# Filling TensorE's waits ahead of the first attention scores with products of a matrix of ones

## The chip, the cores and the metric

One core of a Trainium2 chip runs the whole kernel in one launch. The metric is the device time of the kernel in microseconds (us), the median of the runs shown. All times below are us unless ns is written.

## What is computed

One transformer layer with adaptive normalisation, 16 batches of 256 tokens with 128 features, all in 32 bit floats. Cut to what matters:

```
mod = (silu(c) @ wmod)  -> sa, ca, ga, sb, cb, gb          # c is 16 x 128
h = layernorm(x) * (1 + ca) + sa
x = x + ga * attention(h)      # 16 heads of 8 dimensions, 256 x 256 scores, softmax
h = layernorm(x) * (1 + cb) + sb
x = x + gb * ffn(h)            # a dense MLP and 6 experts (top 2), the experts' sum
                               # turned by expm(gens[0]) ... expm(gens[3]), mixed by a gate
```

The attention of one batch is `softmax(q k^T / sqrt(8)) v`, then a product with `wo`. The four matrix exponentials are made in the kernel: each generator is scaled down, a Taylor series of ten terms is summed by Horner's rule, and the result is squared up to sixteen times.

## The kernel before

**Stages.** The attention runs first, one batch (256 tokens, two tiles of 128) a step, then the feed-forward part in 8 blocks of 4 tiles. `iterations` (line 320) issues the attention's steps for every engine: steps -4, -3, -2, then `between`, then -1, 0, a hardware loop over twelve batches, and the last three batches. Each step has 16 slots, one for each head. In step b TensorE computes the row-wise scores of batch b+1 (`scores`, line 868, only to find the row maxima), the transposed scores of batch b (`scores_t`, line 874), the products with v (`pv`, line 778), and the preparation of batch b+3: it turns the normalised x (line 907), multiplies it by the q and k weights (line 917) and by the v weights (line 925). So steps -3, -2 and -1 prepare batches 0, 1 and 2, and step -1 is also the first with scores.

**Who waits for whom.** Every engine runs its own list in order and waits on semaphores. TensorE's list begins with a turn of the bias vectors (line 753), a turn of `silu(c)` (line 756), and the products that give the modulation (lines 760 to 764). ScalarE copies the turned c out of PSUM. VectorE then has `modulations` (lines 1125 to 1146), which TensorE's turn of the first x waits for (`mod_ok`, `bo_sum_ok`), and after it, in order, the statistics of batch 1 and the split of q and k of batch 0 into two parts (lines 348 and 350). SyncE waits for that split and issues eight loads that build the q and k stacks of the batch (line 382), which the first scores wait for. GpSimd fills constants and stacks (lines 432 to 516) and normalises x (lines 495 to 501).

**Between steps -2 and -1** TensorE sums the absolute generators with the matrix of ones (line 1017). VectorE makes of this the scale of each generator (lines 1159 to 1172). In step -1, slot 1, TensorE waits for the scaled generators (`gen_steps`) and turns them (line 983). The terms of the series (`horner`, line 828) follow in slots 4, 7, 10 and 13 of step -1 and in slots 0, 2, 4, 6, 8 and 10 of step 0; each needs VectorE's evacuation of the one before (`series`, line 1153). Slots 8, 10 and 12 of step -1 also turn the experts' second weights (line 991), slot 14 their bias (line 996).

**Row maxima.** VectorE reduces the scores of each head (line 1294); the scores alternate between two PSUM banks, so the scores of slot n wait for the maximum of slot n-2.

**The spare bank.** `st_bank[0]` takes the transposed scores of the even slots. Its first use is in step 0. `ones` is a matrix of 128 x 128 ones in SBUF that GpSimd fills at the start (line 433, the second step of `const_ok`).

Of the kernel before, what the change touches and what calls it, by code (L numbers as in the profile page):

```python
# [31 lines left out]
P = 128  # L32
# [58 lines left out]
def need(eng, sem, value):  # L91

    if not isinstance(value, int) or value > 0:
        eng.wait_ge(sem, value)
# [7 lines left out]
def build(nc, a, out):  # L102
    with ExitStack() as ctx:
        def sb(name, shape, dt=F32):
            return ctx.enter_context(nc.sbuf_tensor(name, shape, dt))

        def ps(name, shape):
            return ctx.enter_context(nc.psum_tensor(name, shape, F32))

        def sem(name):  # L110
            return ctx.enter_context(nc.semaphore(name))
# [7 lines left out]
        ones = sb("ones", [P, P])  # L119
# [119 lines left out]
        st_bank = [ps(f"st{i}", [P, 512]) for i in range(2)]  # L239
# [10 lines left out]
        const_ok, ffn_const, diag_steps, parts_zero, v_blocks_clear = (  # L250
            sem(n) for n in ("const_ok", "ffn_const", "diag_steps", "parts_zero", "v_blocks_clear"))
# [496 lines left out]

        @block.tensor
        def _(pe):  # L750
            pe.wait_ge(const_ok, 4)
            pe.wait_ge(vec_in, 16)
            pe.transpose(mx[:, 32:32 + NVEC], vec_rows[:], ident[0:NVEC, 0:NVEC])

            pe.wait_ge(c_steps, 3)
            pe.transpose(mx[:, 0:BATCH], c_silu[:], ident[0:BATCH, 0:BATCH]).then_inc(c_turned, 1)
            pe.wait_ge(c_t_ok, 1)
            pe.wait_ge(w_attn_in, 16)

# [7 lines left out]
            def pv(b, u, g):  # L767

                r, i = g // 2, g % 2
                if g == 0:  # L770
                    pe.wait_ge(v_ok, b + 1)
                if i == 0:

                    need(pe, oraw_ok, 2 * b - 1 + r)
                pe.wait_ge(exp_done, 16 * b + 4 * g + 4)
                for t in range(TPB):
                    for j in range(4):
                        last = pe.matmul(pv_bank[r][VW * j:VW * (j + 1), 0:SEQ], v_blocks[:, u, t, 8 * r + 2 * j + i, :],  # L778
                                         prob[:, (4 * g + j) % 8, SEQ * t:SEQ * (t + 1)],
                                         start=(i == 0 and t == 0), stop=(i == 1 and t == TPB - 1))  # L780
                last.then_inc(pv_done, 1)
# [21 lines left out]
            def max_transposes(b, r, bank):  # L803
                pe.wait_ge(max_split, 2 * b + r + 1)
                pe.transpose(bank[:, 0:P], max_tiles[:, r, :].bitcast(F32), ident[:]).then_inc(max_turned, 1)
# [54 lines left out]
            def step(b, f, u):  # L860
# [17 lines left out]
                for n in range(HEADS):  # L878
# [17 lines left out]
                    if n == SLOT["pv3"] and post:  # L896
                        pv(b - 1, ul, 3)
                    if n == SLOT["x_turn"] and pre:
                        pe.wait_ge(xhat_ok, b3 + 1)
                        if f == -3:  # L900
                            pe.wait_ge(mod_ok, 3)
                            pe.wait_ge(bo_sum_ok, 1)
                        need(pe, qk_ok, b3)
                        if f == 1:
                            pe.wait_ge(residual_ok, b)
                        for t in range(TPB):
                            last = pe.transpose(mx[:, P * t:P * (t + 1)], xhat[:, t, :], ident[:])  # L907
                        last.then_inc(x_turned, 1)
                    if n == SLOT["max_turn1"] and live:
# [2 lines left out]
                            pe.wait_ge(v_ok, b3)  # L912
                        max_transposes(b, 1, my)
                    if n == SLOT["qk"] and pre:
                        pe.wait_ge(h_ok, b3 + 1)
                        for i, w in enumerate(w_qk[ul % 2]):
                            last = pe.matmul(mx[:, SEQ * i:SEQ * (i + 1)], w, h_t[:], start=True, stop=True)  # L917
                        last.then_inc(qk_done, 1)
# [59 lines left out]
                        horner(SERIES_AT.index((f, n)))  # L978
                    if f == -1:
                        if n == 1:  # L980
                            pe.wait_ge(gen_steps, 8)
                            for g in range(NG):
                                last = pe.transpose(pv_bank[1][:, P * g:P * (g + 1)], gen[:, g, :], ident[:])
                            last.then_inc(gen_turned, 1)
                        if n == 8:
                            pe.wait_ge(w_ffn_in, 16)
                        if n in (8, 10, 12):
                            k = (n - 8) // 2
                            need(pe, ew2_t_ok, k)
                            for c in range(4):  # L990
                                last = pe.transpose(pv_bank[0][:, P * c:P * (c + 1)], ew2[:, 4 * k + c, :], ident[:])
                            last.then_inc(ew2_turned, 1)
                        if n == 14:
                            pe.wait_ge(ew2_t_ok, 3)
                            pe.wait_ge(eb2_in, 16)
                            pe.transpose(pv_bank[0][:, 0:EXPERTS], eb2[:], ident[0:EXPERTS, 0:EXPERTS]).then_inc(ew2_turned, 1)
# [17 lines left out]
            def between():  # L1014

                pe.wait_ge(gen_abs_ok, 1)
                pe.matmul(pv_bank[0][:], ones[:], gen_abs[:].rearrange("p g j -> p (g j)"), start=True, stop=True).then_inc(gen_sums_done, 1)

            iterations(pe, step, between)

            def m2(q, p, c):
# [475 lines left out]
```

## Time and profile before

| what | value |
|---|---|
| median of 3 runs | 540.59 us (540.43 to 540.59) |
| the profiled execution | 544.38 us |
| its span, first to last instruction | 542.7 us |
| TensorE matmul busy | 504.0 us, 93% of the span |
| TensorE weight load busy | 396.5 us, 73% |
| VectorE busy | 433.4 us, 80% |
| ScalarE busy | 313.6 us, 58% |
| GpSimd busy | 217.7 us, 40% |
| mean granted TensorE clock | 0.965 |

Busy is the time in which the engine had an instruction of its own in work. A granted clock of 1.00 is TensorE's upper level, 2.4 GHz, and 0.50 its lower, 1.2 GHz. The span leaves out 1.7 us of the profiled execution's time that lies before the first and after the last instruction. The matmul's busy time counts from the start of an instruction to its modelled end, so that the distance from one start to the next is the better measure of what an instruction costs; the chain of work gives this distance. A 32 bit product appears as two matmul records.

### The profile page before, as it was taken

The numbers are of one execution on the slowest core, as the hardware profiler recorded it, in microseconds if no ns is written. First come the engines' busy times: TensorE is split into PE (matmuls) and PEld (weight loads), VectorE is DVE, ScalarE is ACT, GpSimd is POOL, SyncE is SP. The second block draws the span as 40 slices with busy tenths as digits, with TensorE's granted clock in tenths as the row PEclk, the third lists the DMA queues.
The fourth block names the chain that finished last, engine by engine and source line by source line (L and its number), as shares of the span: only waits on it lengthen the run. The fifth ranks groups of instructions, "written<-read, shape, count | busy, mean of one in ns | idle before, by whom it ended". The sixth has DMA issues, their size and how long they took to land.

```text
span 542.7 us, 13749 instructions
## 1 busy us (share of the span) xinstructions
PE 504.0 (93%) x4259; PEld 396.5 (73%) x4259; DVE 433.4 (80%) x1203; ACT 313.6 (58%) x647; POOL 217.7 (40%) x335
## 2 busy tenths in 40 slices
PE   2489999999999999999999999999999999999993
PEld 1357766676666676666666789989898989898992
DVE  7755888888888888888897369798989888888754
ACT  1121567778877778777875545555555555555441
POOL 7751254443344433334243042525343433435222
PEclk9866999999999999999997999999999999999997
DMA  7730333322233333333202000101101020101000
GB/s 223 252 92 2 89 81 72 92 70 73 72 88 89 89 89 86 83 88 72 59 14 62 0 1 1 40 10 26 26 16 32 0 48 0 48 0 29 1 21 19
DMA packets 33654, 30.66 MB, mean 56 GB/s; under 512 B 3223, under 2 KB 32452, under 8 KB 33492
## 3 DMA queue, kind: packets, MB, share of 16 engines
q1 hardware_dynamic: 33620, 30.23, 20.5%
q8 instruction: 18, 0.29, 0.2%
q14 instruction: 16, 0.13, 0.1%
HBM read 10.78 MB, written 2.14 MB: 24 GB/s over the span
## 4 chain that ended last, share of the span: by engine, by line
PE 75%; DVE 11%; POOL 5%; issue 3%; ACT 3%; DMA 1%; SPq 0%; DVEq 0%; ACTq 0%; POOLq 0%
PE smax L868 16%; PE pv L778 11%; PE st L1034 11%; PE smax L1060 10%; PE mx L917 3%; PE pv L1034 3%; PE pv L828 3%; PE pv L817 2%; PE my L925 2%; PE st L874 2%; DVE row_max L1294 2%; POOL h L478 2%; DVE st L1210 1%; DVE nb L1222 1%; POOL h L480 1%
## 5 line engine op out<-in xcount | busy, mean ns | idle before, releaser
L1294 DVE TENSOR_REDUCE row_max<-smax 128x2 f32<-128x512 f32 x256 | 165.3, 684 | 30.4 <-PE smax L868 29.9
L652 ACT ACTIVATE prob<-st 128x512 f32<-128x512 f32 x256 | 140.2, 589 | 54.8 <-PE st L874 54.1
L722 ACT ACTIVATE prob<-smax,vec_cols 128x512 f32<-128x512 f32 x128 | 87.7, 685 | 93.7 <-PE smax L1060 93.2
L1060 PE MATMUL smax<-stacks 128*128 128x512 f32 x384 | 119.7, 420 | 0.0
L1034 PEld LDWEIGHTS st<-ew_rot,prob 128*128 128x128 f32 x768 | 99.8, 191 | 15.6 <-ACT prob L722 7.8
L868 PE MATMUL smax<-stacks 60*128 60x256 f32 x512 | 104.9, 318 | 2.8 <-DVE row_max L1294 2.1
L1034 PE MATMUL st<-ew_rot,prob 128*128 128x128 f32 x768 | 101.8, 275 | 4.8 <-ACT prob L722 4.8
L868 PEld LDWEIGHTS smax<-stacks 60*128 60x128 f32 x512 | 73.3, 190 | 44.0 <-DVE row_max L1294 21.8
L874 PE MATMUL st<-stacks 62*128 62x256 f32 x512 | 102.8, 314 | 0.8 <-ACT prob L652 0.8
L874 PEld LDWEIGHTS st<-stacks 62*128 62x128 f32 x512 | 71.4, 186 | 2.8 <-ACT prob L652 1.2
L778 PE MATMUL pv<-prob,v_blocks 128*32 128x256 f32 x1024 | 69.2, 388 | 0.0
L1060 PEld LDWEIGHTS smax<-stacks 128*128 128x128 f32 x384 | 63.5, 190 | 6.0
L1363 DVE SCALAR_TENSOR_TENSOR v_blocks<-st,w_gate,v_blocks 128x128 f32<-128x128 f32 x192 | 53.9, 341 | 11.9 <-PE st L1034 11.4
L778 PEld LDWEIGHTS pv<-prob,v_blocks 128*32 128x32 f32 x1024 | 26.9, 110 | 20.2 <-issue 0.8
L462 POOL TENSOR_SCALAR ve<-mv 128x4 f32<-128x4 f32 x16 | 3.7, 229 | 85.9 <-DVE mv L1215 85.9
L547 POOL TENSOR_TENSOR wo_gated<-w_attn,gate_b 128x128 f32<-128x128 f32 x16 | 7.3, 457 | 73.0 <-PE mx L800 57.6
L1034 PEld LDWEIGHTS pv<-w_ffn,prob 128*128 128x128 f32 x256 | 33.5, 191 | 2.7
L1034 PE MATMUL pv<-w_ffn,prob 128*128 128x128 f32 x256 | 33.7, 274 | 0.0
L495 POOL TENSOR_SCALAR var_eps<-mv 128x2 f32<-128x2 f32 x17 | 3.7, 220 | 63.6 <-DVE mv L1313 63.5
L917 PE MATMUL mx<-h_t,w_attn 128*128 128x256 f32 x64 | 20.8, 454 | 1.3 <-ACT h_t L657 1.3
L657 ACT ACTIVATE h_t<-mx,mod_t 128x256 f32<-128x256 f32 x16 | 9.0, 564 | 22.2 <-PE mx L907 22.2
L570 POOL TENSOR_TENSOR rot<-v_blocks,prob 128x512 f32<-128x512 f32 x8 | 11.0, 1370 | 25.4 <-DVE v_blocks L1363 25.4
(215 smaller groups left out, 795.2 us busy)
## 6 DMA issues: line engine op xcount, KB each, us to landing
stacks<-qk_parts SPq DMA_DIRECT2D x128, 128.0 KB, 2.5
w_ffn<-in_w_ffn SPq DMA_DIRECT2D x1, 2051.0 KB, 16.7
gate_b<-mod_dram SPq DMA_DIRECT2D x16, 128.0 KB, 2.9
mod_b<-mod_dram SPq DMA_DIRECT2D x16, 128.0 KB, 2.9
out<-prob SPq DMA_DIRECT2D x8, 256.0 KB, 2.3
stacks<-max_rows SPq DMA_DIRECT2D x64, 8.0 KB
mod_b<-mod_dram SPq DMA_DIRECT2D x16, 64.0 KB, 3.2
w_attn<-in_w_attn SPq DMA_DIRECT2D x1, 768.0 KB, 4.9
```

The costliest lines, as they stand in the source:

```text
L570: pool.tensor_tensor(diff[:], acc[:, 1 - p], abel[:, 1 - p], ALU.subtract).then_inc(diff1, 1)
L652: act.activation(prob[:, n % 8, :], st_bank[n % 2][:], ACT.Exp, scale=SCALE).then_inc(exp_done, 1)
L722: act.activation(hid[:, c % 4, :], smax_bank[c % 2][:], ACT.Gelu, bias=b1c[:, c:c + 1]).then_inc(gelu_ok, 1)
L778: last = pe.matmul(pv_bank[r][VW * j:VW * (j + 1), 0:SEQ], v_blocks[:, u, t, 8 * r + 2 * j + i, :], prob[:, (4 * g + j) % 8, SEQ * t:SEQ * ...
L828: last = pe.matmul(pv_bank[1][:, P * g:P * (g + 1)], gen_t[:, g, :], (rot if k else ident4)[:, g, :], start=True, stop=True)
L868: return pe.matmul(smax_bank[n % 2][:, SEQ * t:SEQ * (t + 1)], q_stack[row:row + TERMS, un, m, P * t:P * (t + 1)], k_stack[row:row + TERMS ...
L874: return pe.matmul(st_bank[n % 2][:, SEQ * t:SEQ * (t + 1)], k_stack[row:row + TERMS + 2, u, m, P * t:P * (t + 1)], q_stack[row:row + TERM ...
L917: last = pe.matmul(mx[:, SEQ * i:SEQ * (i + 1)], w, h_t[:], start=True, stop=True)
L1034: last = pe.matmul(bank[:, EMB * t:EMB * (t + 1)], hid[:, c % 4, P * t:P * (t + 1)], w, start=first and t == 0, stop=final, skip_group_che ...
L1060: last = pe.matmul(smax_bank[c % 2][:], w1_parts[:, wi, P * c:P * (c + 1)], xn_parts[:, p, xi, :], start=i == 0, stop=i == 2)
L1294: dve.tensor_reduce(row_max[:, (u + 1) % 2, place(n, u + 1)[2], :], smax_bank[n % 2][:].rearrange("p (t k) -> p t k", t=TPB), AX_X, ALU.ma ...
L1363: last = dve.scalar_tensor_tensor(out=acc[:, p, t, :], in0=st_bank[e % 2][:, EMB * t:EMB * (t + 1)], scalar=w_gate[:, p, t, e:e + 1], in1= ...
```

## The change

A helper `keep_busy(n)` multiplies the matrix of ones by itself n times, each into the first 128 columns of `st_bank[0]`, and waits for nothing and signals nothing. TensorE calls it at seven places of its list, each ahead of a wait that it already has: 6 products once the ones are filled (with a new wait for that) ahead of the constants and bias vectors, 5 ahead of `silu(c)`, 4 ahead of the turned c and the attention weights, 14 ahead of each turn of x and 3 ahead of each q and k product in steps -3 and -2, and 9 in slot 1 of step -1 ahead of the scaled generators. That is 58 products in all, counting the repeats. Nothing is removed or moved, and no other engine's list changes.

```diff
+            def keep_busy(n):
+
+                for _ in range(n):
+                    pe.matmul(st_bank[0][:, 0:P], ones[:], ones[:], start=True, stop=True)
+
+            pe.wait_ge(const_ok, 2)
+            keep_busy(6)
             pe.wait_ge(const_ok, 4)
             pe.wait_ge(vec_in, 16)
             pe.transpose(mx[:, 32:32 + NVEC], vec_rows[:], ident[0:NVEC, 0:NVEC])
 
+            keep_busy(5)
             pe.wait_ge(c_steps, 3)
             pe.transpose(mx[:, 0:BATCH], c_silu[:], ident[0:BATCH, 0:BATCH]).then_inc(c_turned, 1)
+            keep_busy(4)
             pe.wait_ge(c_t_ok, 1)
             pe.wait_ge(w_attn_in, 16)
...
                     if n == SLOT["x_turn"] and pre:
+                        if f < -1:
+                            keep_busy(14)
                         pe.wait_ge(xhat_ok, b3 + 1)
...
                     if n == SLOT["qk"] and pre:
+                        if f < -1:
+                            keep_busy(3)
                         pe.wait_ge(h_ok, b3 + 1)
...
                     if f == -1:
                         if n == 1:
+                            keep_busy(9)
                             pe.wait_ge(gen_steps, 8)
```

## Rows read from the trace of the kernel before

**Rows 1.** The granted clock in 40 equal slices of 13.6 us, in tenths
```profile
PEclk9866999999999999999997999999999999999997
```

**Rows 2.** TensorE by stretch: length, busy (count), granted clock, DMA share, GB/s
```profile
23.50:30.40 6.90, 6.24 (x16) 0.51 0.49 133
30.40:33.80 3.40, 0.89 (x7) 0.99 0.05 13
33.80:50.80 17.00, 17.00 (x62) 0.50 0.23 61
50.80:55.70 4.90, 4.48 (x28) 1.00 0.18 47
```

**Rows 3.** The timeline up to step -1: start, us, engine, instruction, [idle before <-releaser]
```profile
11.18 4.30 DVE L1127 TENSOR_SCALAR mod_t<-mod_t 128x16 f32<-128x16 f32 x1
...
11.94 3.51 POOL L504 MEMSET v_blocks<- 128x4096 f32 x1
...
15.70 0.66 PE L907 MATMUL mx<-ident,xhat 128*128 128x128 f32 x2 [4.79 <-DVE bo_sum L1132]
...
20.80 0.69 DVE L350 TENSOR_TENSOR qk_parts<-qk,qk_parts 128x512 fp32r<-128x512 f32 x1
...
21.52 15.97 SPq L382 DMA_DIRECT2D stacks<-qk_parts  x16
...
23.50 0.69 PE L907 MATMUL mx<-ident,xhat 128*128 128x128 f32 x2 [3.56 <-POOL xhat L501]
...
29.41 0.93 PEld L868 LDWEIGHTS smax<-stacks 60*128 60x128 f32 x4 [1.50 <-DMA stacks<-qk_parts]
...
29.52 0.69 DVE L1159 TENSOR_REDUCE nrm<-pv 128x4 f32<-128x512 f32 x1 [5.16 <-PE pv L1017]
...
30.56 0.44 PE L907 MATMUL mx<-ident,xhat 128*128 128x128 f32 x2
...
40.42 0.69 DVE L1153 SCALAR_TENSOR_TENSOR rot<-pv,ident 128x512 f32<-128x512 f32 x1 [1.39 <-PE pv L828]
```

**Rows 4.** The chain of work in steps -2 and -1: start, us, engine, line
```profile
26.92 0.85 PE my L925 x4
...
33.51 0.92 PE pv L983 x4
34.43 1.15 PE smax L868 x4
35.58 2.00 PE mx L917 x4
37.58 0.72 PE smax L868 x2
38.31 2.00 PE pv L828 x8
...
41.03 1.15 PE my L925 x4
...
46.06 1.04 PE pv L991 x4
```

**Rows 5.** The same chain later on
```profile
52.16 0.59 PE pv L991 x4
52.74 0.43 PE smax L868 x2
53.17 1.09 PE pv L828 x8
...
55.27 0.42 issue
...
60.29 0.87 PE mx L917 x4
...
63.11 0.64 PE my L925 x4
```

**Rows 6.** The costliest group of VectorE on the page
```profile
L1294 DVE TENSOR_REDUCE row_max<-smax 128x2 f32<-128x512 f32 x256 | 165.3, 684 | 30.4 <-PE smax L868 29.9
```

## The prediction

> **What bounds the kernel now.** I began with the page. TensorE has an instruction in work for 93% of the span, and its chain of work sets the end from step 0 on. So a microsecond by which step 0 starts earlier should be a microsecond at the end. The granted clock in 40 slices [rows 1] then shows where TensorE runs slowly: slices 2, 3 and 4 (from 13.6 to 54.3 us) are below 9, and after them only slice 22, at about 290 us, and the last one, where TensorE has finished.
>
> The windows make this exact [rows 2]. The clock is at its lower level from 23.5 to 30.4, at the upper one from 30.4 to 33.8, at the lower one again from 33.8 to 50.8, and at the upper one from there on. Between 30.4 and 33.8 TensorE was busy for only 0.89 of 3.4 us, and the clock fell at the end of it. In the 17 us that follow TensorE was busy all the time, at 1.2 GHz, and so it was the bound. That is step -1, the stretch that the change aims at. One warning on the page's figures: the slices before 23 us show 9, but the instructions there are as long as at 0.50. The first turn of x takes 0.66 at 15.70 and the second 0.69 at 23.50, against 0.44 at 30.56, at the upper level [rows 3]. I take the first 19 us as slow too.
>
> The third view is the timeline [rows 3], for what ends each wait. The first turn of x, at 15.70, waited 4.79 us for VectorE's modulation. That was held by one operation of 4.30 us (line 1127) on 16 columns, which lasts exactly until GpSimd's fill of `v_blocks` (11.94 + 3.51 = 15.45) is over. The second turn, at 23.50, waited 3.56 us for GpSimd's x. The first scores, at 29.41, waited for the stack loads, which SyncE issued from 21.52 on, after VectorE's split had ended at 20.80 + 0.69 = 21.49. The generators' turn, at 33.51, waited from 31.00 (30.56 + 0.44) for VectorE's chain, which starts at 29.52 when TensorE's sums are done. None of these waits shortens by a product of ones in itself. What the products can do is raise or hold the clock, and delay what stands behind them.
>
> **The price of one product.** The nearest rows are real 128 x 128 products in 32 bits, one of which is two records. At the lower level, two of them take 0.85 (line 925) [rows 4], so 0.43 each. At the upper level, four take 1.09 (line 828), 0.27 each, and two take 0.64 (line 925), 0.32 each [rows 5]. Half of 0.43 is 0.21. I take 0.27, with 0.21 and 0.32 as ends, because line 828 is the longer block of like products.
>
> **The first 15 products (6, 5, 4).** Six (2.6 at most) and five (2.1 at most) lie ahead of TensorE's first two instructions, whose operands come from loads and from VectorE. Four cost 1.7 at the lower level, and I count all of it as delay of the modulation's products. That is covered: line 1127 starts at 11.18 and would start at 12.9, but it ends when GpSimd's fill ends, at 15.45, in either case [rows 3]. The Trainium skill (SBUF — State Buffer, on the shared port pair) says the same of the mechanism: the port pair of VectorE and GpSimd is an exclusive lock, and the loser blocks for the whole instruction. The row's 4.30 us for 16 columns agrees. Cost: 0. If the cover were gone, 1.7.
>
> **Fourteen ahead of the first turn.** They start at about 11 to 12. At the upper level they take 14 x 0.27 = 3.8 and end at the 15.70 of before. At the lower level they take 6.0 and end at about 18.0, 2.3 late. But the clock rose at the end of the stretch to 30.4, in which TensorE was busy for 6.24 of 6.90 with real products [rows 2], and the block of ones is as dense. So I expect it to rise within the block at the latest, and the turn to be 0 to 1.7 late. What waits for it is the split of batch 0: it ended at 21.49, after VectorE had worked through the modulation and the statistics of batch 1. With the clock up, the q and k products take 0.87 instead of 2.00 [rows 4, 5], which gives back 1.1, and the three products ahead of them (0.8) run while ScalarE makes h. So q and k come from 1.1 earlier to 0.6 later than before. Early gains nothing, as VectorE's split stands behind its own work on batch 1. I take 0, with 0.6 late as the bound. The stack loads, and with them the first scores at 29.41, stay where they are. The next fourteen begin at about 19.5 and end, at 3.8, at about 23.3, before the 23.50 at which x comes. Cost: 0. The sums of line 1017 then end some 2 us earlier than 29.5, and VectorE's chain of generators (29.52 to 33.51, 4.0 us) with them.
>
> **Nine ahead of the generators' turn.** They start at 31.0. At 0.27 they take 2.4, so TensorE reaches the turn at 33.4, and the scaled generators are there by then. Gain: 0.1 over 33.51. With the ends 0.21 and 0.32 the turn is at 32.9 to 33.9. If the generators alone decided, it would be at about 31.5, so the block eats up to 2 us; that is the price of holding the clock.
>
> **Step -1 at the upper level.** From 33.51 to 51.03 the chain is TensorE's alone, and this is the main term. Piece by piece, lower level [rows 4] to upper level [rows 5]: the generators' turn 0.92 to 0.59 (by line 991, which turns four matrices too), 0.33; three pairs of heads, 1.15 to 2 x 0.43 each, 0.87; three single heads, 0.72 to 0.43, 0.87; q and k, 2.00 to 0.87, 1.13; three Horner terms, 2.00 to 1.09, 2.73; v, 1.15 to 0.64, 0.51; two turns of the experts' weights, 1.04 to 0.59 and about 0.8 to 0.59, 0.65. Sum: 7.1 us. The rest, from 51.03 to step 0, was at the upper level already.
>
> What is late next is VectorE. To start step 0, fifteen of the step's maxima at 684 ns [rows 6] and four evacuations of the series at 0.69 [rows 3] must be done, 13.0 us, with the statistics of the next x about 14. From about 33 that is 47. TensorE's own time to step 0 was 55.69 (55.27 + 0.42) less 33.51, 22.2, and becomes 15.1: from 33.4 to 48.5. So the two are nearly even, and the wait of 0.42 at 55.27 [rows 5] remains. I take 0.2 off for further bubbles between them. The next stacks' loads (issued from 21.52 to 37.49) are there by then.
>
> **Sum.** 0.1 + 7.1 - 0.2 = 7.0 us less. The profiled execution, 544.38, becomes 537.4. It stands 3.8 above the median of 540.59, and the difference is carried over to the median: 533.6.
>
> A rule speaks for less. The Trainium skill (TensorE: Matmul & The Clock Gate, Part 1) says that for modelling the clock's ramp penalty is below 1% of a typical kernel span. By it the whole gain would be under 5.4 us, and the time above 535.2. Here the trace disagrees so far: 17 us at half clock in one stretch [rows 2] hold 7.1.
>
> **Rivals.**
> *The clock falls once more while TensorE waits for the first scores.* With the sums done at about 27.2, TensorE now has nothing to do from there to 29.41, 2.2 us in which it was at the sums before. For it: with 0.89 busy in 3.4 us the clock did fall [rows 2]. Against it: here the scores and the turn of x come earlier in the quiet stretch, and dense work on either side. Then the nine run at the lower level in part (up to 1.4 dearer) and so do the pieces up to q and k (0.3 + 0.3 + 0.6): 1.4 to 2.6 of the gain are lost, 535.0 to 536.2. Chance 0.2.
>
> *The clock is down for all of step -1, slower than before.* The same fall, and the nine don't bring it back, as 17 us of real work didn't [rows 2]. Then the nine take 9 x 0.43 = 3.8, the turn of the generators is at 34.8 instead of 33.51, and the rest is as before: 541.9. The point that decides is whether the nine bring the clock back where the mix of scores, turns and Horner terms did not; they are as dense as the stretch after which it rose at 30.4, which speaks against it. Chance 0.08.
>
> *Products of ones don't count for the clock at all.* All blocks then cost 0.43 a product. The first turn of x comes 2.3 late, q and k 2.9, and with another 6.0 the second turn 5.4. The sums are then 6 late, VectorE's chain with them, and the generators' turn, behind nine more, 6.9: 547.5. The sums of line 1017, with ones as one operand, lie in the dense stretch that ended with a rise, which speaks against it. Chance 0.03.
>
> *Nothing changes.* The fill raises the clock only where TensorE waits anyway, and the 17 us stay: 540.6. Chance 0.04.
>
> *The low slice at 290 us moves.* All later work shifts by 7 us, and that slice has a clock of 0.7 to 0.8 over 13.6 us [rows 1], so 2.7 to 4.1 us of full clock are lost there. Whether the fall happens depends on where the quiet stretch lies. If it goes, the time is 530.5; if it grows by a third, 534.7. Chance that it goes 0.05.
>
> **How the numbers follow.** The forecast has 0.6 and is 533.6; its own range, from the ends of the product's price and the bubbles, is 532.6 to 534.8. The range reaches from 531.6, between that and the vanished slice, to 538.0, beyond the first rival. A measurement of this kernel can tell about 0.2%, 1.1 us, from no change. Faster by more: the forecast, the first rival, the moved slice, 0.85. Within: 0.05, mostly the last but one rival. Slower: 0.10.
>
> **What the changed profile would show.** The granted clock at 0.5 at most in short stretches between about 15 and 51, and at 1.0 from 33.5. The first scores still at 29.4 with the stack loads as their releaser. The generators' turn near 33.4 with no wait ahead of it. Horner terms of step -1 at 1.09 and not 2.00. Step 0 at about 48.5, with VectorE's maxima as the wait ahead of it, and from there on the same distances as before. The forecast is wrong if the first scores come later than 29.7, if the clock is 0.5 anywhere from 34 to 50, or if step 0 is early but the end is not.

## The result, and the profile after

The changed kernel took 537.38 us in the median of 22 executions (533.77 to 541.19), the kernel before 546.32 on the same chips (537.21 to 556.45). The ratio of the executions that are compared is 0.9942, with a 95% interval of 0.9919 to 0.9965: 3.1 us less, where 7.0 were forecast. The ratio leaves out what lies over 1.5% above a kernel's fastest execution, which is 12 of the 22 of the kernel before and none of the changed one, so the medians differ by more (8.9) than the ratio says. With all 22 executions of each, the means are 547.5 and 537.4, 10.1 apart.

The profiled execution of the changed kernel took 535.51, its span is 533.8. The granted clock in 40 slices, which answers to [rows 1]:
```profile
PEclk9999999999999999999998999999999999999998
```
The dip between 13.6 and 54.3 us is gone. By stretch (TensorE busy, granted clock, DMA), which answers to [rows 2]:
```profile
24.00:30.40 6.40, 5.19 (x19) 0.73 0.45 122
30.40:33.80 3.40, 3.30 (x26) 1.00 0.09 21
33.80:48.00 14.20, 13.78 (x82) 1.00 0.33 88
...
278.00:290.00 12.00, 11.13 (x91) 0.86 0.26 68
```
The stretch from 30.4 to 33.8, with 0.89 us of work before, is full, and step -1 (33.8 to 48.0) runs at the upper level throughout. Two short falls are left: 0.73 over 6.4 us is 3.5 us at the lower level, and 0.86 over 12 us at the hand-over to the feed-forward part is 3.4, where the kernel before had 6.8. The timeline of step -1, which answers to [rows 3] (L755 is the product of ones, L919 the turn of x, L878 the scores, L998 the generators' turn, L838 the Horner terms):
```profile
15.47 0.41 PE L919 MATMUL mx<-ident,xhat 128*128 128x128 f32 x2 [1.48 <-DVE bo_sum L1147]
...
23.28 0.44 PE L919 MATMUL mx<-ident,xhat 128*128 128x128 f32 x2 [2.04 <-POOL xhat L501]
...
26.95 1.53 PE L1032 MATMUL pv<-gen_abs,ones 128*128 128x512 f32 x2
28.42 0.73 PE L878 MATMUL smax<-stacks 60*128 60x256 f32 x4
30.36 0.44 PE L919 MATMUL mx<-ident,xhat 128*128 128x128 f32 x2 [1.21 <-POOL xhat L501]
30.64 2.17 PE L755 MATMUL st<-ones 128*128 128x128 f32 x18
32.65 0.61 PE L998 MATMUL pv<-ident,gen 128*128 128x128 f32 x4
...
35.72 1.16 PE L838 MATMUL pv<-ident,gen_t 128*128 128x128 f32 x8
...
47.97 0.35 PE L878 MATMUL smax<-stacks 60*128 60x256 f32 x1 [0.41 <-issue]
```
Step 0 starts at 47.97 instead of 55.69, 7.7 earlier. So in these two executions the forecast stretch gave what it was to give, and the whole span is 8.9 shorter. The question is why the ratio says less than half of that.

### The profile page after: what moved, and what is told of

It is laid out like the page before. It is cut to its first block, busy times and chain, and to the rows that moved or that the text cites. A ratio compares the mean times of both kernels' runs of the same rounds, so it can differ in the third digit from the quotient of the medians.

```text
span 533.8 us, 13981 instructions
## 1 busy us (share of the span) xinstructions
PE 506.2 (95%) x4375; PEld 401.7 (75%) x4375; DVE 433.0 (81%) x1203; ACT 313.6 (59%) x647; POOL 218.2 (41%) x335
## 4 chain that ended last, share of the span: by engine, by line
PE 74%; DVE 11%; POOL 5%; issue 4%; ACT 3%; DMA 1%; SPq 0%; DVEq 0%; ACTq 0%; POOLq 0%
PE smax L878 16%; PE pv L788 11%; PE st L1049 11%; PE smax L1075 11%; PE pv L1049 3%; PE mx L931 3%; PE pv L827 3%; PE pv L838 2%; PE my L939 2%; DVE row_max L1309 2%; PE st L884 2%; POOL h L478 2%; DVE st L1225 1%; DVE nb L1237 1%; POOL h L480 1%
## 5 line engine op out<-in xcount | busy, mean ns | idle before, releaser
L878 PE MATMUL smax<-stacks 60*128 60x256 f32 x512 | 102.9, 312 | 3.0 <-DVE row_max L1309 2.2
L878 PEld LDWEIGHTS smax<-stacks 60*128 60x128 f32 x512 | 71.3, 185 | 43.4 <-DVE row_max L1309 22.4
L630 ACT ACTIVATE v_blocks<-h,nb,rs 128x128 f32<-128x128 f32 x32 | 13.8, 484 | 11.4 <-DVE nb L1237 11.4
```

What stands on the lines that cost most here:

```text
L630: last = act.activation(dst(t), src(t), ACT.Identity, scale=rs2[:, k, t:t + 1], bias=nb2[:, k, t:t + 1])
L878: return pe.matmul(smax_bank[n % 2][:, SEQ * t:SEQ * (t + 1)], q_stack[row:row + TERMS, un, m, P * t:P * (t + 1)], k_stack[row:row + TERMS ...
```

## The experiments

**The changed kernel again, and its parts.** Four kernels were run beside the kernel before. `same_again` is the changed kernel as it is.

> The changed kernel as it is. Its executions lie between 533.8 and 541.2 us, those of the kernel before between 537.2 and 556.5. Theory A (the place at which the clock falls and rises differs between executions, and the spread is only that): the execution that is profiled here has, where it is over 537 us, more time at the lower granted clock than the 3.4 + 3.4 us of the first profile before its tail (up to 14 us more in one of 541), and everything else lies as before: the first scores at 28.4 to 29.5, step 0 within 2 us of 48 unless the clock was down in step -1. Theory B (the spread comes from loads or from the start of the program): the same time at the lower clock, and later first scores or longer waits for loads.

Measured: 535.39 to 540.92 in 12 executions, median 537.86, with the kernel before at a median of 541.35 in 35. The profiled execution was a quick one and repeats the first trace, so it shows nothing of the long ones.

```diff
                         if n == 1:
-                            keep_busy(9)
                             pe.wait_ge(gen_steps, 8)
```


> Without the nine products ahead of the generators' turn. Theory A: they hold the clock through the wait before the turn; without them the clock is down for a part of step -1 in most executions, which costs up to 7 us there, while the two microseconds that they take are saved where the clock stays up. So slower than the changed kernel by 2 to 6 us in the mean. Rival (the nine are not needed, the blocks of fourteen have already raised it): 1 to 2 us faster than the changed kernel.

Measured: 536.05 to 555.57. The mean is 541.8 against 538.2 for `same_again`, 3.7 more, but the medians are the same, 537.91 and 537.86. Ten of 14 executions took 536.05 to 540.43 and four took 548.67 and more, and these four make the whole difference. None of the ten has a trace. Those of 537.6 to 538.0 have a mean granted clock of 0.978 to 0.982, and those of 537.1 to 538.0 of `same_again` 0.982 to 0.986, so the clock may be down for longer in them too, at a price that the nine products left out pay back. That is argued only, and so theory A's "in most executions" is not shown. The profiled one, 551.29, is one of the four and shows both places where the clock can be lost. First the timeline, then two stretches:
```profile
30.37 0.64 PE L919 MATMUL mx<-ident,xhat 128*128 128x128 f32 x2 [1.27 <-POOL xhat L501]
32.60 1.12 PE L997 MATMUL pv<-ident,gen 128*128 128x128 f32 x4 [1.59 <-DVE gen L1186]
...
37.53 2.07 PE L838 MATMUL pv<-ident,gen_t 128*128 128x128 f32 x8
...
55.32 0.35 PE L878 MATMUL smax<-stacks 60*128 60x256 f32 x1 [0.41 <-issue]
```
```profile
30.40:50.80 20.40, 18.81 (x66) 0.50 0.20 52
286.00:316.00 30.00, 29.01 (x159) 0.60 0.10 28
```
The Horner terms take 2.07 again and step 0 starts at 55.32. The order matters: the clock fell at about 30.5 us, during the turn of x (0.64 instead of 0.44), and the wait of 1.59 opened only at 31.0. So what is missing here is not something that fills the wait and holds the clock, but something that brings it back, as the next trace shows. And at the hand-over 0.60 over 30 us is 24 us at the lower level.

```diff
-            pe.wait_ge(const_ok, 2)
-            keep_busy(6)
...
-            keep_busy(5)
...
-            keep_busy(4)
...
-                        if f < -1:
-                            keep_busy(14)
...
-                        if f < -1:
-                            keep_busy(3)
```


> Only the nine products, nothing ahead of the earlier steps. Theory A: where the clock is up at 31 us they hold it, as in the changed kernel, and where it is down they cost 3.8 us and raise it: about 1 to 3 us slower than the changed kernel. Rival (the early blocks carry the gain): as the kernel before or up to 1.3 us slower than it, 541 to 542 against its quick executions.

Measured: 535.80 to 545.29, mean 539.5, so 1.4 above `same_again`, which is within the scatter of 12 executions each. The profiled execution shows how the nine work when the clock is down:
```profile
30.34 0.69 PE L913 MATMUL mx<-ident,xhat 128*128 128x128 f32 x2
30.82 3.77 PE L755 MATMUL st<-ones 128*128 128x128 f32 x18
34.43 0.60 PE L990 MATMUL pv<-ident,gen 128*128 128x128 f32 x4
...
49.37 0.35 PE L874 MATMUL smax<-stacks 60*128 60x256 f32 x1 [0.41 <-issue]
```
They took 3.77 (0.42 each, the lower level), and the turn behind them took 0.60, the upper one. So they cost 1.6 more than at the upper level, and step 0 came at 49.37, only 1.4 later than with all 58. So in the traces the nine alone carry most of the change in step -1. The times say less: the median, 539.87, is above the 537.91 of `no_nine`, and only the long executions are rarer, one of 12 above 545 against four of 14.

`steps_only` keeps the 14 and 3 of steps -3 and -2 and drops the rest.

> Only the products in steps -3 and -2 (14 and 3, twice), neither the first 15 nor the nine. If the first 15 matter only by an earlier clock for the modulation's products, which GpSimd's fill hides, this equals the kernel without the nine within 0.5 us. If they are needed for the clock to be up in step -3, the first turn of x comes up to 2 us later than there and the time follows by up to 1 us.

Measured: 537.65 to 555.61, mean 546.7, median 545.87, six of twelve above 547. It is worse than `no_nine`, and neither forecast fits, as it is 4.9 above that in the mean. The profiled execution (553.93) has the clock down from 30 us to 60 and again for 24 us at the hand-over. With the sums done early and no nine, TensorE idled 2.31 us ahead of the first scores, and the clock fell at 29.9, right behind that wait. The generators' turn (31.16) followed the turn of x without a wait there, so these 30 us at the lower level don't come from the wait that the nine stand in.

**What a fall at the hand-over costs.** Both long traces had it, so the next kernels fill that place. The last attention step (f = 15) gets products of ones behind the work of slots 1, 3, 4 and 5, into PSUM bank `pv_bank[0]`, which is free there.
```diff
+            HAND = {1: 4, 3: 3, 4: 3, 5: 4}
...
                         if n in (11, 13, 15):
                             rotate_product((n - 11) // 2)
+                        for _ in range(HAND.get(n, 0)):
+                            pe.matmul(pv_bank[0][:, 0:P], ones[:], ones[:], start=True, stop=True)
```


> The kernel before as it is, for a second trace of it. Theory A (what differs between executions is where the clock falls and for how long, in step -1 and again at the hand-over to the feed-forward part at about 290 us): an execution of 550 to 556 has the clock down for some 24 us from 290 on, as the kernels with 549.5 and 552.2 us of span had; one of 537 to 541 has it down for 3 to 10 us there. Theory B (the length is fixed by the kernel): down for 6.8 us from 290 on, as in the first trace, whatever the time.

> The kernel before with 14 products of ones at the hand-over alone (4, 3, 3 and 4 of them in slots 1, 3, 4 and 5 of the last attention step, into a bank that is free there). Theory A: half of the spread of the kernel before is made at the hand-over, by a fall of the clock of 3 to 24 us. With the waits filled there it stays up, and the executions of 546 to 556 go: all between 535 and 545, the remaining spread being step -1's. The 14 cost at most 3.8 us where the clock stayed up. Theory B (long executions are made elsewhere): a spread up to 556 as before, and 2 to 4 us slower throughout.

> The changed kernel with the same 14 at the hand-over. Theory A: no fall at either place, so all executions within 1.5 us of each other, at 531 to 535, and 7 us ahead of the kernel before with the same 14 where that has its clock down in step -1. Theory B: 533.8 to 541.2 plus 2 to 4.

> The changed kernel with six at the hand-over (2 each in slots 3, 4 and 5). Theory A: if six are enough to keep the clock, 1 to 2 us quicker than with 14; if not, as the changed kernel, 533.8 to 541.2, plus up to 1.

`before_again` took 544.59, with 17 us at 0.50 in step -1 as in the first trace (its clock was down from 23.9 us on, 27 us in all) and 6.8 at the hand-over. Neither theory's special case came up.

The kernel before with the 14 took 539.2 and 539.3 in two executions and 547.5 to 549.3 in four. The forecast that those of 546 and more go was wrong: they stay. In the one that was traced, 547.49, the loss is step -1's alone:
```profile
30.00:62.00 32.00, 29.85 (x108) 0.52 0.25 67
284.00:310.00 26.00, 25.43 (x239) 1.00 0.12 33
```
The changed kernel with the 14 took 537.08 to 538.43. The spread of six executions is 1.35, where 22 of the changed kernel had over 7 us, as theory A had it. The level was wrong: 537 and not 531 to 535, 3.3 over the quickest execution of the changed kernel. And the clock did fall ahead of the nine. Its trace (L755 is again the product of ones), and the clock in four stretches:
```profile
28.30 0.73 PE L880 MATMUL smax<-stacks 60*128 60x256 f32 x4 [1.50 <-DMA stacks<-qk_parts]
30.44 0.44 PE L921 MATMUL mx<-ident,xhat 128*128 128x128 f32 x2 [1.41 <-POOL xhat L501]
30.71 3.80 PE L755 MATMUL st<-ones 128*128 128x128 f32 x18
...
49.29 0.35 PE L880 MATMUL smax<-stacks 60*128 60x256 f32 x1 [0.41 <-issue]
```
```profile
14.00:38.00 24.00, 19.23 (x108) 0.86 0.56 182
30.80:34.10 3.30, 3.30 (x18) 0.50 0.15 40
38.00:48.00 10.00, 10.00 (x62) 1.00 0.06 18
278.00:304.00 26.00, 25.43 (x226) 1.00 0.11 33
```
Waits of 1.50 for the loads and 1.41 for x have only the first scores between them, the clock fell at 30.8, and the nine brought it back by 34.1. They took 3.80 instead of 2.17, and step 0 came at 49.29 instead of 47.97. So 1.3 of the 3.3 us are step -1's, if the quickest execution of the changed kernel had step 0 at 48 like its traces, and about 2 are left for the 14. The profiled executions of `hand_light` and `hand_mid` (below) show the same fall, at 30.2 and 30.8, with the nine at 3.36 and 3.63 and step 0 at 49.28 and 49.53. Where the nine are missing, a fall at nearly the same place lasts: from 30.5 to 51 in `no_nine`, which lacks nothing else, and from 31.3 to 62.0 in the kernel before with the 14. These traces show best what the nine do to a clock that is already down.

With the hand-over held in both, the change is worth 545.3 - 537.7 = 7.6 in the mean of six executions each, but only 1.5 against the two quick executions of the former and 11.6 against its longest. How often the long case comes decides it, and six executions don't fix that. Six products (`hand_light`) gave 534.11 to 538.60, four of six at 534.1 to 534.4. The profiled one was the 538.60, which still fell at the hand-over (0.87 over 26 us, 6.8 us) besides the cold nine.

**The kernel before in its commoner execution.** Both traces so far were of 544.4 and 544.6, but the largest group of executions of the kernel before, some four in ten, lies at 539.7 to 541.6.

> The kernel before, for a trace of its commoner execution. Both traces so far are of 544.4 and 544.6 us with the clock down for 17 and 27 us from 34 us on; most executions take 540.3 to 541.5 with a mean clock of 0.979 to 0.981, which is some 9 us less of it. Theory A: in an execution near 540.5 the clock comes back earlier in step -1, after 3 to 10 us, and step 0 starts 3 to 5 us before the 55.7 of the first trace. Then the profiled execution overstated what step -1 costs, and that is why the measured gain is 3 and not 7. Rival: step -1 is slow for 17 us in these too, and the 4 us are at the hand-over, which the change doesn't reach.

> The same again, as one execution shows one case. Near 540.5: as for the third. At 550 to 556: down for about 24 us at the hand-over (theory A), for the usual 3 to 7 there and longer in step -1 (rival).

> The changed kernel once more. At 533.8: no fall at either place. At 538 to 541: step 0 still at 48 to 49.5, and the clock down for 7 to 14 us at the hand-over at 284. Rival: the hand-over as in the first trace, 3.4, and step 0 2 to 5 us later than 48.

> The kernel before with the 14 at the hand-over once more, for a trace of its other case. At 539.2: the clock is down in step -1 for at most 10 us, and step 0 starts before 52; at 547 to 549 for 30 us, as in its first trace. The difference of some 9 us between the two is then step -1's alone.

`before_third` took 540.18 and `before_fourth` 540.27, and both show what theory A said. The timeline of the third:
```profile
33.53 1.12 PE L983 MATMUL pv<-ident,gen 128*128 128x128 f32 x4 [2.51 <-DVE gen L1172]
...
38.45 1.77 PE L828 MATMUL pv<-ident,gen_t 128*128 128x128 f32 x8
...
42.10 1.16 PE L828 MATMUL pv<-rot,gen_t 128*128 128x128 f32 x8
...
51.32 0.35 PE L868 MATMUL smax<-stacks 60*128 60x256 f32 x1 [0.41 <-issue]
```
```profile
33.80:50.80 17.00, 17.00 (x86) 0.82 0.26 70
284.00:300.00 16.00, 14.81 (x103) 0.79 0.17 52
```
The clock comes back within the first Horner term, after some 6 us, and the second takes 1.16. Step 0 starts at 51.32, 4.37 before the first trace's 55.69, and the execution is 4.20 shorter; the hand-over is the same in both (0.79 over 16 us, 6.8 us at the lower level). `before_fourth` has step 0 at 51.43. So the whole difference between an execution of 540.2 and one of 544.4 is how long step -1 was slow. `after_third` (535.55) repeats the first trace of the changed kernel. `hand_before2` was another long one: 549.38, with 34 us at the lower level from 31 us on, so the quick case of that kernel has no trace.

**The changed kernel's own spread.** Four more kernels were run side by side. `hand_mid` has nine at the hand-over, `no_early` is the changed kernel without the first 15.

> The changed kernel beside the next three on one chip. As so far 533.8 to 541.2, mean 537 to 538. If its long executions are the hand-over's, a trace of one over 537 shows the clock down for more than 3.4 us from 284 on and step 0 at 48 to 49.

> Six products at the hand-over besides. Theory A (the hand-over makes the changed kernel's spread, and even a few products there shorten or spare the fall): mean 1 to 2.5 us below the changed kernel's of the same call, most executions at 534.1 to 534.5. Rival (no effect, the six only cost): the same spread, 0.5 to 1 above it.

> Nine at the hand-over (2, 2, 3 and 2 in slots 1, 3, 4 and 5). Between the six and the fourteen: if the fall is spared more often than with six, a narrower spread (534.5 to 536.5); each product past the waits costs 0.2 to 0.3 us. Rival: the spread of the six, and 0.8 above it.

> The changed kernel without the first 15 products (6, 5 and 4), the rest as it is. Theory A: the first 15 have the clock up by 9 us, so that the turn of x finds its block of fourteen done at 15.5. Without them the clock rises only in the block of fourteen and the turn comes at 16.5 to 17.5 (17.3 without the nine too); as the split of batch 0 waits for VectorE's own work, the stack loads start at 21.5 all the same, and the time is the changed kernel's within 0.5 us. Rival: the later turn delays the loads, the first scores come after 29.5, and the time is 1 to 2 us above the changed kernel's.

`after_fourth` took 533.78 to 541.14, mean 537.95, and its profiled execution is one of the longer ones, 538.62. By stretch:
```profile
30.40:48.00 17.60, 17.10 (x106) 1.00 0.27 72
280.00:296.00 16.00, 14.64 (x83) 0.68 0.18 51
```
Step -1 is as in the quick trace (step 0 at 48.19), and the hand-over has 0.68 over 16 us, 10.2 us at the lower level against 3.4. Half of these 6.8 us is 3.4, and the execution is 3.1 longer than the first. With six products there (`hand_light2`) five of six executions took 534.05 to 534.47 and one 537.21, mean 534.76. In the profiled one no fall is recorded until TensorE had finished:
```profile
0.00:34.00 34.00, 24.53 (x164) 1.00 0.63 197
34.00:530.00 496.00, 479.81 (x4225) 1.00 0.18 48
```
Its waits of 1.51 for the loads and 1.39 for x are as long as those of `hand_after`, and here the clock stayed up, with the nine at 2.17. This version beats both kernels: 3.2 below the changed one in the mean, and 0.9871 (0.9819 to 0.9923) against the kernel before. Nine (`hand_mid`) took 534.64 to 536.36, mean 535.3: a little steadier, a little dearer. `no_early` took 533.73 to 545.57, mean 538.6, 0.6 above the changed kernel's and not to be told from it by 12 executions each, though its longest is beyond all 47 of the changed kernel. Its first turn of x came at 15.70, with 0.40 of wait to spare, and step 0 at 48.21. So the first 15 change nothing that these runs can tell.

## Why the prediction was right or wrong

**Step -1 at the upper level: right.** Forecast 15.1 us from the generators' turn to step 0, measured 15.3 (32.65 to 47.97), against 22.2 before. The clock stayed up, the terms took 1.16 each (an instruction's own length; from start to start they take the 1.09 of the forecast), and the 0.41 ahead of step 0 stayed (forecast as a wait for VectorE's maxima; the row names no engine for it).

**The nine: right, and they do more than thought.** 2.4 forecast, 2.17 measured at the upper level (and 3.77 at the lower). The turn came at 32.65, not 33.4, as the block and VectorE's chain started a little earlier. I had them hold the clock through the wait for VectorE. That fits: in three traces of the kernel before the clock was up when this wait began and fell at 33.0 to 33.8, and in the four of the changed kernel it stayed up. But the traces of `only_nine`, `hand_after`, `hand_light` and `hand_mid` show the nine also bringing it back after a fall that came ahead of them.

**The first scores: misread.** I took the 1.50 us beside the first scores in [rows 3] for a wait of TensorE for the loads. It is the weight load's idle time, and it lasted as long as the sums did. The scores followed the sums. With the sums done earlier they came at 28.42. The loads are close behind, as `no_early` shows, where the scores waited 1.20 for them and came at 29.64. It gave nothing, since x came at 30.4 in any case. In some traces it opened a stretch instead: where the second block ran wholly at the upper level, the sums were done by 27, and TensorE waited 1.5 us for the loads and 1.4 for x. There the clock fell in `hand_after`, `hand_light` and `hand_mid`.

**The first 15 and the blocks of fourteen: partly.** The first 15 and the first fourteen were hidden, as forecast. The second fourteen ended at 21.2, not 23.3, so 2.04 us of wait stayed open. The clock fell at 24.6, behind the next three products, and was back at 28.0, during the sums, ahead of the nine. The rival of a fall around the first scores, with the nine at the lower level and 1.4 to 2.6 us lost, was not seen in the four traces of the changed kernel. It came in the three traces of it with products added at the hand-over, which are the same program up to step -1, and put step 0 at 49.3 to 49.5 instead of 48.0 to 48.2.

**The step that failed is the last one of the sum, "the difference is carried over to the median".** The 7.0 us were worked out against an execution of 544.38, and I carried them over to a median of 540.59 without a reason, as if the 3.8 us between the two were a constant on top of the same work. They were not constant. They were themselves the thing that the change removes: in executions near 540.2 step -1 is slow for 6 us and not for 17, and step 0 starts at 51.3. Against those the change gains 51.3 - 48.0 = 3.3 us in step -1, and the ratio says 3.1. That the two agree so closely is partly luck: the trace of 535.5 is 4.7 quicker than that of 540.2, the rest being the hand-over's (3.4 us at the lower level against 6.8), and the changed kernel's mean, 537.4, gives that rest back. And over all executions the means differ by 10.1: against the long ones of the kernel before the change gained far more, and why is not traced. The median itself came from three executions, all of the commoner case; 22 have a median of 546.32. I had both numbers, and the rows to ask what 3.8 us between executions of one program could be.

**The hand-over: seen, and sized too small.** I gave it 3 us up or 1 down and a chance of 0.05. It is a fall of 3.4 or 10.2 us at the lower level in one and the same program, in executions of 535.5 and 538.6, and of up to 24 us in its variants. With fourteen products there the spread of six executions is 1.35, with nine 1.7. So it makes a good part of the changed kernel's spread of 533.8 to 541.2. That it makes all of it is not shown: the executions of 540.8 to 541.2 have no trace, and nine at the lower level add 1.3. In the kernel before I have no trace of an execution of 546 or more. That those of 556 have the 24 us seen in `no_nine` and `steps_only` is likely by their times and by their mean granted clock, 0.944 as in the `steps_only` trace of 553.93, and argued only. Why none of the 47 executions of the changed kernel took over 541.2 is open.

**The ramp rule** (the Trainium skill, TensorE: Matmul & The Clock Gate, Part 1: below 1% of a typical span) holds by the ratio, 0.58%, and the time stayed above its 535.2. It doesn't hold for single executions of this kernel: step 0 came 7.7 us earlier from one trace to the other, 1.4% of the span.

## What to carry to other kernels

Before a gain is worked out from one profiled execution, compare its time with the other executions; where they differ by more than noise, what differs may be the very thing that the change is about, and the gain has to be given for each case. Where waits let TensorE's clock fall, a few products of a matrix of ones in a wait are cheap. In the traces here a short block right ahead of the dense stretch did more than the 49 others, as it brought the clock back where it had already fallen. Look for the second such place at once: here it was the hand-over, where six products were worth 3.2 us in the mean, as much as the ratio gives the change itself.

## What the runs showed of the hardware

The same program, with the same work at the same place, had the clock down in step -1 for 6 or 17 us, and with products at the hand-over alone for 31 or 34 us (`hand_before`, `hand_before2`). TensorE busy throughout did not bring it back sooner: 17.00 of 17.00 us busy at 0.50. Nine products of ones back to back ran at the lower level in three traces with a recorded fall, and the clock was down only from 30.8 to 34.1, 30.2 to 33.6 and 30.8 to 34.1. Why the ones do it and the mix of scores, turns and Horner terms often does not is open.

The granted clock can stand at 1.00 ahead of its first recorded change though the clock is down. In `only_nine` the stretch from 24 to 34 us stands at 1.00, while nine products took 3.77 us there, as at the lower level:
```profile
24.00:34.00 10.00, 9.39 (x31) 1.00 0.34 92
```
So in the first part of a trace the length of an instruction, and not the clock's row, tells the level. That holds for the stretch up to 34 us of `hand_light2` too, where the nine at 2.17 and the turn of x at 0.44 speak for the upper level.
